# Issuing twelve of the sixteen q·k products ahead of the wait for the copy of the transposed v

## What was changed

In each half the 16 products of q·k are issued in two parts. Products 4 to 15 come right after the transposes of v; products 0 to 3 come after the wait for the copy to vst. In the first half the wait for `qkb` (biases added to q and k) is moved ahead of products 4 to 15. The new slots `qk0a` and `qk1a` count the first part; nobody waits for them by name.

```diff
-           'vT0', 'qk0', 'vT1', 'qk1', 'av0', 'av1', 'expert', 'wout', 'yT']
+           'vT0', 'qk0a', 'qk0', 'vT1', 'qk1a', 'qk1', 'av0', 'av1', 'expert',
+           'wout', 'yT']
...
                 tinc(li)
+                tensor.wait_ge(smV, vv(i, 'qkb'))
+                for ol in range(4, 16):
+                    li = tensor.matmul(out=psa[:, 128 * ol:128 * (ol + 1)],
+                                       lhsT=qoct[:, 128 * ol:128 * (ol + 1)],
+                                       rhs=koct[:, 128 * ol:128 * (ol + 1)],
+                                       start=True, stop=True)
+                tinc(li)
                 tensor.wait_ge(smS, sv(i, 'vst0'))
-                tensor.wait_ge(smV, vv(i, 'qkb'))
-                for ol in range(16):
+                for ol in range(4):
...
                 tinc(li)
+                for ol in range(4, 16):
+                    og = 16 + ol
+                    li = tensor.matmul(out=psa[:, 128 * ol:128 * (ol + 1)],
+                                       lhsT=qoct[:, 128 * og:128 * (og + 1)],
+                                       rhs=koct[:, 128 * og:128 * (og + 1)],
+                                       start=True, stop=True)
+                tinc(li)
                 tensor.wait_ge(smS, sv(i, 'vst1'))
-                for ol in range(16):
+                for ol in range(4):
```

## What the kernel has to compute

```python
xn = _layernorm(x)
# attention over the 16 heads of one token, not over tokens
q = xn @ Wq + bq
kv = (xn @ Wdown + bdown) @ Wup + bup          # split per head into k and v
att = softmax(einsum('bthd,btgd->bthg', q, k) / sqrt(64))
attn = einsum('bthg,btgd->bthd', att, v) @ Wout + bout
# one of 8 experts per token (top 1), scaled by its probability
ffn = take_expert(xn @ expert_w[e].T + expert_b[e], argmax(probs)) * max(probs)
out = x + attn + ffn
```

## Baseline

| what | value |
|---|---|
| time, median of 2 runs | 2732.0 us (2719.01 to 2744.99) |
| the profiled execution's own time | 2722.24 us |
| its span, slowest core (core 3) | 2720.7 us |
| spans of the 8 cores | 2699.9 to 2720.7 us |
| TensorE busy | 1888.1 us, 69% |
| VectorE busy | 860.0 us, 32% |
| ScalarE busy | 570.5 us, 21% |
| mean granted TensorE clock, core 3 | 0.823 |
| share of PE in the chain that ended last | 57% |

### Its profile

One profiled execution on the slowest core, in us unless ns is written; L12 is line 12 of the kernel. 1 busy time (PEld: TensorE's weight loads), 2 busy tenths in 40 slices (PEclk: granted clock), 3 DMA queues, 4 the chain that ended last, 5 costly groups with the idle time before them and its releaser, 6 DMA issues.

```text
span 2720.7 us, 39244 instructions; the slowest of 8 cores (2699.9 to 2720.7 us)
## 1 busy us (share of the span) xinstructions
PE 1888.1 (69%) x16622; PEld 1535.5 (56%) x16622; DVE 860.0 (32%) x1041; ACT 570.5 (21%) x866; POOL 106.6 (4%) x210
## 2 busy tenths in 40 slices
PE   0111157878787878687887878787868787787877
PEld 0111146656575757575666656566657566666755
DVE  2111123242424242333324242424242332424241
ACT  0122232130303031312112130303131212213030
POOL 0000000000000000000000000000000000000000
PEclk9955577888797979798878888797969788887878
DMA  5365533425151415152423334151515242332413
GB/s 154 125 210 184 201 131 131 149 94 186 63 190 62 183 62 217 63 202 78 184 96 135 144 110 170 63 172 75 189 63 202 78 171 109 136 144 94 170 63 139
DMA packets 60800, 366.47 MB, mean 135 GB/s; under 512 B 7107, under 2 KB 8131, under 8 KB 26580
## 3 DMA queue, kind: packets, MB, share of 16 engines
q1 hardware_dynamic: 31828, 179.41, 19.8%
q0 software_dynamic: 28800, 184.56, 17.5%
HBM read 330.39 MB, written 33.55 MB: 134 GB/s over the span
## 4 chain that ended last, share of the span: by engine, by line
PE 57%; DMA 17%; DVE 11%; ACT 4%; issue 4%; DVEq 4%; ACTq 2%; SPq 1%; POOL 0%; POOLq 0%
PE psb L829 28%; DMA exbuf<-exscratch 9%; DMA y_f<-exw 6%; PE psb L737 5%; PE psb L881 5%; PE psa L728 4%; PE psb L778 3%; PE psa L760 2%; PE psa L894 2%; DVE exbuf L301 1%; DVEq L218 1%; ACTq L511 1%; DVE pav L465 1%; DVE qoct L397 1%; DVE y_f L490 1%
## 5 line engine op out<-in xcount | busy, mean ns | idle before, releaser
L829 PE MATMUL psb<-xe,exbuf 128*128 128x256 bf16 x8192 | 972.8, 284 | 128.7 <-DVE xe L474 69.0
L829 PEld LDWEIGHTS psb<-xe,exbuf 128*128 128x128 bf16 x8192 | 827.5, 102 | 277.1 <-issue 153.3
L474 DVE TENSOR_TENSOR xe<-xnf,mrep 128x2048 bf16<-128x2048 bf16 x96 | 116.2, 1224 | 466.5 <-PE psb L829 462.7
L702 PE MATMUL psa<-idbf,exbuf 128*128 128x128 bf16 x512 | 50.0, 284 | 209.4 <-DVE exbuf L301 206.8
L778 PE MATMUL psb<-lat,wup_sb 128*128 128x256 bf16 x1024 | 149.0, 301 | 34.0 <-ACTq L511 27.0
L728 PE MATMUL psa<-rT_sb,xnf 128*128 128x8 f32 x512 | 111.4, 361 | 85.3 <-DVEq L218 85.3
L702 PEld LDWEIGHTS psa<-idbf,exbuf 128*128 128x128 bf16 x512 | 46.9, 133 | 212.5 <-issue 212.1
L728 PEld LDWEIGHTS psa<-rT_sb,xnf 128*128 128x128 f32 x512 | 110.4, 332 | 88.8 <-issue 88.8
L778 PEld LDWEIGHTS psb<-lat,wup_sb 128*128 128x128 bf16 x1024 | 103.5, 107 | 82.5 <-issue 62.1
L737 PE MATMUL psb<-xnf,wq_sb 128*128 128x256 bf16 x1024 | 148.2, 319 | 0.0
L490 DVE COPY y_f<-psb 128x2048 f32<-128x2048 f32 x16 | 36.7, 2292 | 342.6 <-PE psb L886 342.6
(11 more groups left out here) (123 smaller groups left out, 1616.4 us busy)
## 6 DMA issues: line engine op xcount, KB each, us to landing
exbuf<-exscratch SPq DMA_DIRECT2D x128, 1024.0 KB, 5.5
exbuf<-exscratch POOLq DMA_DIRECT2D x128, 1024.0 KB, 8.4
y_f<-exw SPq DMA_DIRECT2D x64, 512.0 KB
x_t<-x POOLq DMA_DIRECT2D x32, 512.0 KB, 5.5
exscratch<-exbuf POOLq DMA_DIRECT2D x8, 2048.0 KB, 11.7
out<-outsb POOLq DMA_DIRECT2D x32, 512.0 KB, 7.1
y_f<-wq SPq DMA_DIRECT2D x8, 512.0 KB
y_f<-wo SPq DMA_DIRECT2D x8, 512.0 KB
```

The lines of the kernel that those rows point to most:

```text
L474: vector.tensor_tensor(out=re(xe[:, 2048 * (ex_i % 2):2048 * (ex_i % 2) + 2048], "p (cc t) -> p cc t", t=256), in0=src0, in1=m1.broadcast_ ...
L702: li = tensor.transpose(out=psa_bf[:, 1024 * (kd % 4) + 128 * jo: 1024 * (kd % 4) + 128 * (jo + 1)], in_=exbuf[:, 1024 * jo + 128 * kd:102 ...
L829: li = tensor.matmul(out=pout(m), lhsT=exbuf[:, eb + 1024 * k + 128 * m: eb + 1024 * k + 128 * (m + 1)], rhs=xe[:, xb + 256 * k:xb + 256 * ...
```

## Expected

The prediction took TensorE to be bounded, where the change acts, by waiting for ScalarE's copy, not by work. From 2732 us it took 45 us less a few for the clock, about 41 us, giving 2691 us, range 2662 to 2714.

## Measured

New time over old: 0.9888, so faster.

| | before | after |
|---|---|---|
| time, median | 2724.66 us (10 runs) | 2695.81 us (11 runs) |
| ratio | | 0.9888, interval 0.9857 to 0.9918 |
| span of the profiled run, slowest core | 2720.7 us | 2684.7 us |
| spans of the 8 cores | 2699.9 to 2720.7 us | 2670.7 to 2684.7 us |
| mean granted TensorE clock, slowest core | 0.823 | 0.822 |

The kernel is faster by 1.12% (0.82 to 1.43%), which is 2724.66 x 0.0112 = 30.5 us. The ratio leaves out the slow runs (2822.15 us before; 2763.18 and 2753.36 us after, in which the cores of one die had a lower clock than the others), while the medians include them.

What follows compares the result with a forecast made beforehand.

Steps and rivals of the forecast that it cites:

- Twelve are 1.40 us, 45 us in all: q·k groups: twelve products at 0.116 us run during ScalarE's copy, two groups a tile, 16 tiles, saving 45 us.
- The saving should pass through: After q·k: first two experts follow without a wait, pav's transposition has slack on DVE, weight loads follow TensorE's finished experts.
- The clock term: First experts: 1.40 us more expert work may run at half speed, losing 0.7 us a tile, 11 us in all.
- I forecast 45 less a few: Whole kernel: 45 us saved in q·k, less a few for TensorE's clock, about 41 us.
- less slow work ahead of the experts: Stretch before the experts: with less half-speed work there, 1.40 us more expert work may run at half speed.
- The strongest way to be slower: Experts: clock rises much later, gain lost, another pair 1.37 us dearer twice a tile, 2776 us; over 2% slower given 0.04.
- The way to be faster: Slow stage and experts: shorter gaps keep clock up, 1.37 us and some 2 us return, about 2640 us; over 2% faster 0.22.

## Review

### Why the prediction was right, and where it was off

The prediction said 2691 us, 41 us saved; measured were 2695.81 us and 30.5 us. The direction, the place and the range were right; one term was too small. That the time itself came within 5 us has some luck in it: the forecast started from 2732 us, a median of two runs, and with the later median of 2724.66 us the same 41 us would have given 2684 us.

**The main cause of the outcome.** Twelve of sixteen q·k products now run while ScalarE copies the transposed v, so that two waits of 2.29 and 2.18 us a tile shrink to 0.79 us each, and the stretch from the v transposes to the unit products falls from 12.69 to 9.99 us: 2.70 us x 16 tiles = 43 us. TensorE's granted clock takes about 13 us back: the first pair of experts (experts 0 and 1, 128 products) went from 15.96 to 16.54 us and the second (2 and 3) from 15.73 to 15.96 us, 0.80 us a tile together. The mean granted clock in the first pair was 0.88 before and 0.85 after. 43 - 13 = 30 us.

**"Twelve are 1.40 us, 45 us in all."** This is the saving of moving twelve products of each half ahead of the wait. Right: 1.35 us a half was measured, 43 us. With only the first half's twelve moved the stretch was 1.40 us shorter and the kernel took 2698.91 us (ratio 0.9911); with only the second half's, 1.29 us shorter and 2705.78 us (0.9930).

**"The saving should pass through."** That no other engine would hold TensorE up instead was right; what took a part back was TensorE's own clock. VectorE still waited 5.64 us for TensorE before the second transposition of pav, 5.43 us before, and the wait for the third expert's input stayed 4.30 us.

**The clock term was mis-sized.** The step that was off is "I forecast 45 less a few": the prediction put the price of the clock at 0.7 us a tile, 11 us, and then counted only about 4 of those 11 us. With its own 11 us it would have said 34 us saved. The price measured 0.80 us a tile, 13 us. Its 0.7 us is half of 1.40 us, the saving of one half of the head attention, though both halves come before the experts and save 2.70 us. It also looked for the price in the first pair of experts alone; 0.22 us of the 0.80 us fell in the second pair, 4.9 us after the end of the first. The reason given there, less slow work ahead of the experts, is of the right kind but doesn't tell the size: with only the first half's twelve moved, which leaves the products right ahead of the experts as they were, the first pair lost as much, about 0.2 us, as with only the second half's.

**That it is the clock.** In each of 2160 pairs of experts, from the profiles of all kernels of this case, the duration times the mean granted clock of the pair is 14.05 to 14.15 us; 14.15 us is what the pair took wherever the clock was 1.00 throughout, so nothing but the clock adds more than 0.1 us. And with 42 extra products a tile in the idle times of both kernels the clock stayed at 1.00 through the first pair of experts, which took 14.08 us (to the start of what follows) in both, though the experts began 1.29 us sooner after the v transposes in the changed one. A conflict with weight loads or with another engine would have stayed; it did not. In that pair of kernels the second pair of experts took 16.57 us in the changed one against 15.76 us, at clock 0.84 against 0.89; the two were profiled on different chips. The changed kernel took 2644.17 us (ratio 0.9700) and the unchanged one 2649.53 us (0.9731), intervals that overlap: with extra products in the waits the change is worth little.

The Trainium skill, page "TensorE: Matmul & The Clock Gate", section "Part 1: The HAM clock gate (the "warmup" mystery)", says that the halved clock is the default and that activity releases it, and that the point of the rise depends on the gate's own phase when the products begin. This case's traces agree with the first: the granted clock was 0.52 in the stretch with its waits and 0.96 to 0.98 with extra products in them. With the second they are in keeping, as the first pair falls in classes of some 15.5 and 16.8 us for one program, but no run here shows the phase.

**The strongest way to be slower,** a clock that rises so late that all is lost, 2776 us, did not come. The same mechanism came at under a third of the gain. **The way to be faster,** a clock kept up by the shorter gaps, for about 2640 us, did not come either: the stretch kept its 0.52. Its size was about right for a clock that is kept up, as extra products in the waits gave 2645.03 us.

**What stays open.** Why the whole change costs the experts 0.8 us a tile where moving the twelve products of one half alone costs 0.1 to 0.2 us was not settled. The counts show what happens: first pairs of the long class, some 16.8 us in place of 15.5 us, are 85% of all after the change and 29% before. But no run moved the clock's rise by itself. Nor is it settled that the figures of the halves alone would hold for the full kernels: they were profiled on another chip than the repeated full kernels, one where second pairs took about 15.7 us in 459 of 480 cases, whatever the kernel. Both full kernels, profiled on that chip, would tell.

### What to carry to other kernels

Products that write columns nobody reads can fill the wait for a copy of other columns of the same tensor; their gain is the time they took after the wait, here 0.116 us each. Where the stretch around the wait runs at half clock, charge the work behind it as well: read the duration of the same group tile by tile, because a mean of 15.9 us can be two classes, and 2.7 us less idle time a tile moved most first pairs to the dearer one. To tell the clock from contention, multiply the duration by the mean granted clock: here the product was 14.1 us for fast and slow pairs alike. Time at half clock can cost more than the waits that were removed: thirty extra products a tile, whose results are written over later, took the changed kernel from about 2695 to 2645 us.

### What the runs showed of the hardware that was not expected

- Extra TensorE work in idle times made the kernels 2.7% to 3.0% faster than the kernel before. The four unit products went from 1.81 to 0.96 us and the first pair of experts, in two of the three filled kernels, from 15.96 to 14.08 us.
- The clock fell during unbroken work. With 30 extra products the granted clock was 1.00 in the unit products, 0.58 in the first 4 us of the experts, busy throughout, and 1.00 in the next 4 us. With 42 it did not fall there, in either kernel. In the unchanged kernel with 42 the waits ahead were as long as in the one where it fell (1.1 to 1.6 us in both); there were more products between them.
- A first pair at full clock throughout does not help the second. In the changed kernel with 42 extra products the second pair took 16.57 us, against 15.96 us without them on the same chip, while the first went from 16.57 to 14.08 us. In the unchanged kernel with the same 42, on another chip, the second pair took 15.76 us. The first pair's end lay 4.9 us ahead of it in all of them.
